# Projections inside the dense aggregation passes, and maximum passes that gather every column

**Profiler page.** One profiled execution on the slowest core, in us unless ns is written; L12 is line 12 of the kernel. 1 busy time (PEld: TensorE's weight loads), 2 busy tenths in 40 slices (PEclk: granted clock), 3 DMA queues, 4 the chain that ended last, 5 costly groups with the idle time before them and its releaser, 6 DMA issues.

```text
span 7378.5 us, 94064 instructions
## 1 busy us (share of the span) xinstructions
PE 4972.3 (67%) x33737; PEld 4036.4 (55%) x33737; DVE 3673.9 (50%) x5899; ACT 885.9 (12%) x1264; POOL 3729.3 (51%) x3139
## 2 busy tenths in 40 slices
PE   1444598979766666666666556666666666639596
PEld 1444598979744444444444344444444444439595
DVE  4777412131255565556565555656565656551413
ACT  1999001010100000000000000000000000000000
POOL 4033000000067777777777777777777777730000
PEclk9855798979678888888888768888888888869697
DMA  1123231313122322233233223322232323223132
GB/s 55 68 73 83 83 136 68 139 48 139 35 70 82 87 85 84 83 86 85 83 85 84 75 65 85 86 82 85 84 87 82 86 82 87 79 77 129 57 128 68
DMA packets 266782, 621.07 MB, mean 84 GB/s; under 512 B 102015, under 2 KB 129887, under 8 KB 266734
## 3 DMA queue, kind: packets, MB, share of 16 engines
q1 hardware_dynamic: 166094, 468.53, 19.2%
q0 software_dynamic: 100640, 151.96, 8.6%
HBM read 415.28 MB, written 205.04 MB: 84 GB/s over the span
## 4 chain that ended last, share of the span: by engine, by line
POOL 41%; PE 19%; issue 14%; DVE 7%; DMA 2%; ACT 1%; POOLq 0%; DVEq 0%; ACTq 0%
POOL edge_and_blocks L558 40%; PE ps L771 16%; PE ps L803 2%; DVE edge_and_blocks L1125 2%; DMA edge_and_blocks<-table,idx_stage 2%; DVE edge_and_blocks L1120 1%; POOL agg_sb L558 1%; PE ps L797 1%; ACT nodeT L680 0%; DVE g_sum L1257 0%; DMA table<-agg_sb 0%; DVE h_sb L1165 0%; DVE tmp_sb L1164 0%; DVE group_var L1167 0%; DVE group_mean L1162 0%
## 5 line engine op out<-in xcount | busy, mean ns | idle before, releaser
L558 POOL DMA_INDIRECT edge_and_blocks<-table,idx_stage x2842 | 3408.3, 1199 | 2288.4 <-DMA table<-agg_sb 1422.9
L771 PE MATMUL ps<-edge_and_blocks 128*128 128x288 bf16 x12005 | 1484.4, 288 | 241.8 <-DVE col L1212 111.8
L831 PE MATMUL ps<-tmp_sb,edge_and_blocks 128*128 128x288 bf16 x9408 | 1530.7, 334 | 125.0 <-DVE edge_and_blocks L1109 82.8
L771 PEld LDWEIGHTS ps<-edge_and_blocks 128*128 128x128 fp8e4 x12005 | 1475.0, 146 | 250.9 <-issue 242.7
L831 PEld LDWEIGHTS ps<-tmp_sb,edge_and_blocks 128*128 128x128 bf16 x9408 | 1061.1, 114 | 572.9 <-issue 161.4
L1125 DVE SCALAR_TENSOR_TENSOR edge_and_blocks<-edge_and_blocks,keep_stage 128x96 f32<-128x96 f32 x3136 | 1007.9, 321 | 110.6
L1073 DVE TENSOR_TENSOR edge_and_blocks<-pick_row,node_code 128x6272 bf16<-128x6272 int16 x298 | 1011.8, 3423 | 87.0 <-DVE edge_and_blocks L1125 57.9
L819 PE MATMUL ps<-ident,edge_and_blocks 128*128 128x128 f32 x784 | 193.6, 393 | 1155.9 <-DMA edge_and_blocks<-edge_tail 1155.9
L1115 DVE COPY idx_stage<-src_sb 128x16 int32 x196 | 36.3, 185 | 1545.8 <-DMA edge_and_blocks<-table,idx_stage 1545.3
L819 PEld LDWEIGHTS ps<-ident,edge_and_blocks 128*128 128x128 f32 x784 | 124.0, 195 | 1215.9 <-issue 787.7
L1048 DVE TENSOR_REDUCE part_sum<-ps 128x96 f32<-128x288 f32 x245 | 112.0, 457 | 1270.2 <-PE ps L771 1270.2
(11 more groups left out here) (206 smaller groups left out, 2302.8 us busy)
## 6 DMA issues: line engine op xcount, KB each, us to landing
edge_and_blocks<-adjacency SPq DMA_DIRECT2D x245, 784.0 KB, 4.3
running<-edge_and_blocks SPq DMA_DIRECT2D x200, 768.0 KB, 4.0
edge_and_blocks<-table,idx_stage POOLq DMA_INDIRECT x2842, 2.4
edge_and_blocks<-in_edge_attr SPq DMA_DIRECT2D x196, 224.0 KB
adjacency<-edge_and_blocks SPq DMA_DIRECT2D x49, 784.0 KB
pick_row<-picked SPq DMA_DIRECT2D x198, 64.0 KB, 3.3
edge_and_blocks<-in_edge_attr SPq DMA_DIRECT2D x196, 30.0 KB
table<-agg_sb SPq DMA_DIRECT2D x2, 2352.0 KB, 10.0
```

Of the source, the lines that this page charges most:

```text
L558: pool.indirect_dma_start(to, None, frm, bass.IndirectOffsetOnAxis(ap=idx, axis=0)).then_inc(done, 16)
L771: last = pe.matmul(ps[:, b, 0:PARTS * D], a_buf[:, buf, :, t], parts[:, t, :, :].rearrange("p k f -> p (k f)"), start=(t == 0), stop=(t == ...
L831: last = pe.matmul(ps_pick[p], hot[:, p, t, :], rows.rearrange("p k f -> p (k f)"), start=(t == 0), stop=(t == TILES - 1))
```

**Old kernel.**

| what | value |
|---|---|
| measured, median of 3 runs | 7389.22 us (7383.36 to 7393.8) |
| profiled execution | 7380.33 us, span 7378.5 us |
| busy share of the span | PE 67%, PEld 55%, DVE 50%, ACT 12%, POOL 51% |
| chain that ended last, by engine | POOL 41%, PE 19%, issue 14%, DVE 7% |
| second dense pass (1209.0 to 1506.5 us) | PE busy 297.13 us, granted clock 0.99 |
| first maximum pass, main part (2118 to 4230 us) | 2112 us, POOL busy 1669.08, DVE 1236.82, PE 1411.23, clock 0.83 |
| second maximum pass, main part (4320 to 6465 us) | 2145 us, POOL busy 1700.31, DVE 1267.93, PE 1433.05, clock 0.83 |
| graph norms (6917 to 6984, 7310 to 7378 us) | 67 and 68 us |

**Computes.**

```python
edge_index = jnp.stack([src, dst])
h = jnp.maximum(_layernorm(x), 0.0); x = x + _L0(h)   # two SAGE layers
h = jnp.maximum(_layernorm(x), 0.0); x = x + _L1(h)   # one SAGE layer
h = jnp.maximum(_layernorm(x), 0.0); x = x + _L2(h)   # two maximum layers
h = jnp.maximum(_layernorm(x), 0.0); x = x + _L3(h)   # two GCN layers with graph norm
# SAGE:    segment_sum(h[src], dst) / max(count, 1) @ W_l + b + h @ W_r
# maximum: m = x[src] @ W_msg + edge_attr @ W_edge
#          leaky_relu(where(isneginf(segment_max(m, dst)), 0, ..) + x @ W_root + b)
# GCN:     segment_sum((x @ W)[src], dst) + b, then graph norm over nodes, relu, + identity
```

**Change tried.** When the counts fit, the program runs another list of stages, in which the sum and its projection are one stage. After the sums of a tile, TensorE transposes the tile before it and projects the one before that; ScalarE copies a tile at a time; VectorE takes a group of seven products after the second tile of the next group, and goes on with norm and split there. The parts of the second pass lie over `agg` and `tmp`. The first four dense passes begin with 42 of 49 blocks for their first four tiles, as soon as six groups of parts are there. The maximum passes gather all 32 columns of a step; the one-hot matrices, their products, the split of the features and the rows of picked indices are gone.

```diff
+FUSED = [
+    ("setup",),
+    ("norm", "norm parts"),
+    ("fused", "mean", [("agg", "L0_gnn_W1_l"), ("h", "L0_gnn_W1_r")], "relu", "h2", "parts"),
+    ("fused", "mean", [("agg", "L0_gnn_W2_l"), ("h2", "L0_gnn_W2_r")], "add", "x", "norm parts"),
+    ("fused", "mean", [("h", "L1_gnn_W_self"), ("agg", "L1_gnn_W_neigh")], "add", "x", "norm"),
...
+    ("fused", None, [("agg", "L3_gnn_W1")], "copy", "agg2", ""),
+    ("graphnorm", 0, "h", "h2"),
+    ("fused", None, [("agg", "L3_gnn_W2")], "copy", "agg2", ""),
+    ("graphnorm", 1, "h2", "x"),
+]
+EARLY = (0, 1, 2, 3)
...
@@ tensor
+                def turn_tile(q, g, b):
+                    pe.wait_ge(tile_reduced, tile_at(q, g, b) + TILES * n + 1)
+                    if len(names) == 2:
+                        pe.wait_ge(tile_staged, tile_at(q, g, b) + TILES * n + 1)
+                    wait_from_one(pe, tile_lhs_ready, q * GROUP, g * GROUP + b + TILES * n)
+                    for j in range(len(names)):
+                        last = pe.transpose(ps_turned[:, j, :], node_stage[:, j, b, :], ident[:, :])
+                    last.then_inc(tile_turned, 1)
+                def project_tile(q, g, b):
+                    pe.wait_ge(tile_lhs_ready, tile_at(q, g, b) + TILES * n + 1)
+                    wait_from_one(pe, group_taken, q, g + GROUPS * n)
+                    for j, (_, w) in enumerate(operands):
+                        last = pe.matmul(ps_product[:, b, :], nodeT[:, j, b, :], w_all[:, WEIGHTS.index(w), :],
+                                         start=(j == 0), stop=(j == len(names) - 1))
+                    last.then_inc(tile_projected, 1)
+                def group(q, g):
                     for b in range(GROUP):
...
+                        sum_tile(q, g, b)
+                        if b >= 1:
+                            turn_tile(q, g, b - 1)
+                        elif g:
+                            turn_tile(q, g - 1, GROUP - 1)
+                        if b >= 2:
+                            project_tile(q, g, b - 2)
+                        elif g:
+                            project_tile(q, g - 1, GROUP - 2 + b)
+                def first_group():
+                    pe.wait_ge(parts_ready, GROUPS * n + GROUPS - 1)
+                    for b in range(A_BUFS):
+                        wait_for_tile(0, 0, b)
+                        sum_blocks(b, 0, TILES - GROUP)
+                    pe.wait_ge(parts_ready, GROUPS * n + GROUPS)
+                    for b in range(A_BUFS):
+                        sum_blocks(b, TILES - GROUP, TILES)
...
@@ gpsimd, edge_pass
-                        for s in slots[hf]:
+                        for s in range(HALF):
                             gather(msg[:, hf, s, :], table, idx_stage[:, hf, s:s + 1], q["gathered"][n][hf])
@@ vector, edge_pass
-                            for p in range(len(PICKED[hf])):
-                                uses = PICK_HALVES[p]
-                                dve.wait_ge(pick_ready[p], r * uses + uses * STEPS * n + hf + 1)
-                                if p == 0:
-                                    make_hot(p, 1 - hf)
-                                dve.tensor_reduce(msg[:, hf, PICKED[hf][p], :],
-                                                  ps_pick[p].rearrange("p (k f) -> p f k", k=PARTS),
-                                                  AX.X, ALU.add).then_inc(pick_read[p], 1)
@@ vector, fused pass
+                def group(q, g):
                     for b in range(GROUP):
...
+                        reduce_tile(q, g, b)
+                        if g and b == 1:
+                            take_products(q)
```

More of the change, by code:

```diff
@@ L359, in build @@
         edge_used = sem("edge_used")
[L360 to L364, removed]
         root_staged = sem("root_staged")
@@ L413, in build, with tile_at, wait_from_one @@
         LAST_N = N - LAST * P
+        def tile_at(q, g, b):
+            return q * GROUP + (g * GROUP + b)
+        def wait_from_one(engine, what, q, n):
+            if not isinstance(q, int) or q + n > 0:
+                engine.wait_ge(what, q + n)
         block = ctx.enter_context(nc.Block())
@@ L497, in _, with fused_pass @@
             store_blocks(6, WIN_GROUPS)
+            def fused_pass(n):
+                with sp.Fori(0, GROUPS) as r:
+                    for b in range(GROUP):
+                        uses = len(range(b % A_BUFS, GROUP, A_BUFS))
+                        sp.wait_ge(a_used[b % A_BUFS], r * uses + uses * GROUPS * n + b // A_BUFS + 1)
+                        sp.dma_start(a_buf[:, b % A_BUFS, :, :].rearrange("p n t -> p (n t)").bitcast(bf16),
+                                     adjacency[bass.ds(r * GROUP + b, 1), :, :].rearrange("a p n -> (a p) n")
+                                     ).then_inc(a_loaded[b % A_BUFS], 16)
@@ new lines, in sum_pass, with max_pass @@
+            def sum_pass(q, n, source):
+                sp.dma_start(by_tile(table), node_tile[source][:, :, :]).then_inc(q["table_stored"], 16)
+                with sp.Fori(0, STEPS) as r:
+                    for hf in range(2):
+                        store_running(r, hf, q, n)
+            def max_pass(q, n, source):
+                sp.dma_start(by_tile(table), node_tile[source][:, :, :]).then_inc(q["table_stored"], 16)
+                for hf in range(2):
+                    load_attributes(0, hf)
+                with sp.Fori(0, STEPS - 1) as r:
+                    for hf in range(2):
+                        store_running(r, hf, q, n)
+                        sp.wait_ge(ea_turned[hf], r + STEPS * n + 1)
+                        load_attributes(r + 1, hf)
+                for hf in range(2):
+                    store_running(STEPS - 1, hf, q, n)
@@ L499, in _, with run_stages @@
+            def run_stages(stages):
+                for i, k, stage in numbered(stages):
+                    if stage[0] == "fused":
+                        fused_pass(k)
+                    elif stage[0] == "edges":
+                        sp.wait_ge(stage_done, i)
+                        (sum_pass if stage[2] == "sum" else max_pass)(sets[stage[2]], k, stage[1])
+                sp.wait_ge(stage_done, len(stages))
             sp.wait_ge(ok_ready, 1)
             dense = sp.value_load(ok_i[0:1, 0:1], min_val=0, max_val=1)
[L501 to L538, removed]
@@ L539, in _ @@
-            sp.wait_ge(stage_done, len(STAGES))
+            with sp.If(dense):
+                run_stages(FUSED)
+            with sp.Else():
+                run_stages(STAGES)
             sp.dma_start(by_tile(out[0:LAST * P, :]), x[:, 0:LAST, :]).then_inc(out_stored, 16)
@@ L605, in _, with run_stages @@
             dense = pool.value_load(ok_i[0:1, 0:1], min_val=0, max_val=1)
[L606 to L614, removed]
+            def run_stages(stages):
+                for _, k, stage in numbered(stages):
+                    if stage[0] == "edges":
+                        edge_pass(sets[stage[2]], k)
+            with pool.If(dense):
+                run_stages(FUSED)
+            with pool.Else():
+                run_stages(STAGES)
         @block.scalar
@@ new lines, in fused_pass, with stage_tile, copy_turned @@
+            def fused_pass(n, stage, roots):
+                operands, then = stage[2], stage[5]
+                names = [name for name, _ in operands]
+                def stage_tile(q, g, b):
+                    j = 1 - names.index("agg")
+                    wait_from_one(act, tile_turned, q * GROUP, g * GROUP + b + TILES * n - 6)
+                    act.copy(node_stage[:, j, b, :], node_tile[names[j]][:, bass.ds(tile_at(q, g, b), 1), :]
+                             .rearrange("p t f -> p (t f)")).then_inc(tile_staged, 1)
+                def copy_turned(q, g, b):
+                    act.wait_ge(tile_turned, tile_at(q, g, b) + TILES * n + 1)
+                    wait_from_one(act, tile_projected, q * GROUP, g * GROUP + b + TILES * n - 6)
+                    act.copy(nodeT[0:D, 0:len(names), b, :], ps_turned[:, 0:len(names), :]
+                             ).then_inc(tile_lhs_ready, 1)
+                def group(q, g):
+                    for b in range(GROUP):
+                        if len(names) == 2:
+                            stage_tile(q, g, b)
+                        if b:
+                            copy_turned(q, g, b - 1)
+                        elif g:
+                            copy_turned(q, g - 1, GROUP - 1)
+                        if g and b == 1 and "norm" in then:
+                            group_root(q, roots)
+                group(0, 0)
+                with act.Fori(0, GROUPS - 1) as q:
+                    group(q, 1)
+                copy_turned(GROUPS - 1, 0, GROUP - 1)
+                if "norm" in then:
+                    group_root(GROUPS - 1, roots)
@@ new lines, in run_stages, with stage_group, copy_turned @@
+            def run_stages(stages):
+                roots = 0
+                for i, k, stage in numbered(stages):
```

(179 more changed lines are left out.)

504 lines of the change are left out of this document (181 added, 323 removed).

**Forecast.** The prediction took GpSimd's gathers to bound the maximum passes and TensorE the dense passes. From 7389 us it took 350 and 165, giving 6874, then 6865 us for the setup's lost picking work; range 6790 to 6940.

**After the run.** The edit saved 7.5% of the run time.

The kernel after the change takes 6830.92 us (median of 4 runs, 6825.27 to 6832.86) against 7386.29 us before in the same comparison: a ratio of 0.9249, 95% interval 0.9233 to 0.9265, or 555 us less. The forecast was 6865 us with a range of 6790 to 6940, so it held.

What follows compares the result with a forecast made beforehand.

Steps and rivals of the forecast that it cites:

- The main cause: Maximum passes: VectorE's one-hot comparisons stretch three or four gathers a step to 3.0 to 3.7 us; removing them ends that.
- Its rival: Maximum passes: long gathers come from GpSimd or its queue; 47.8 us a step, about 7665 us; slower by over 0.2%: 0.03.
- the maximum term: Maximum passes: 350 us off the path, from shorter steps and from splits and comparisons removed ahead of the two loops.
- The steps: Maximum passes: 32 gathers at 1.25 us take 40.0 us, 3.3 us less in 98 steps, about 325 us.
- the missing splits and comparisons ahead of the loops: Ahead of the two maximum loops: they slowed the first gathers; their removal saves about 25 us more.
- The dense term: Dense passes: fused projections and the early start end passes sooner, about 165 us together.
- the three passes with two operands: Dense passes with a two-operand projection behind them: each ends some 45 us earlier when fused.
- The work on the path: Dense passes: fused transposes and products stay on TensorE's path, 67 us a pass at low clock, perhaps 45 at higher.
- the early start: Dense passes: it covers the drain of the last group, counted within the 165 us.
- The two passes with one operand: Dense passes with one operand: each ends some 15 us earlier when fused.
- the setup's lost picking work: Setup: the picking work dropped there lowers the forecast from 6874 to 6865 us.

**Why the prediction was right.**

**The main cause, right.** Most of the 555 us comes from the maximum passes: changed alone, they are worth 315 us (7068.5 us against 7383.4). They run faster with three more gathers a step because a long VectorE instruction that reads two tensors of SBUF holds up an indirect gather of GpSimd that begins under it, until it ends. The one-hot comparisons were such instructions, 3.42 us each and three a step. Put back alone, with nobody reading their result, they make the kernel 711 us slower (7541.6 us) and stretch gathers from 0.94 to between 3.1 and 4.0 us. Additions of two float32 tensors, as long, cost 755 us; reductions of one tensor, as long, cost 3 us, which is nothing. That the reductions also write little is not the reason: in the kernel before, a cast of 1632 elements, which reads one tensor and writes it in full in 1.85 us, left its gather at 0.94 us, and a subtraction of as many elements in 1.86 us stretched its gather to 2.23. The prediction read the cause from the overlap of long gathers and comparisons, and from a sum: 29 gathers at 1.25 us are 36.2 us, the step lasted 43.31. Its rival, that GpSimd or its queue was slow by itself and 32 gathers would take 47.8 us a step, is refuted: the step lasts 40.01 us, forecast 40.0.

The Trainium skill, "SBUF — State Buffer", section "Who interferes with whom", says of the port that the two engines share: "A DVE instruction with two SBUF inputs contends with a GpSimd instruction that reads SBUF", and that one with at most one SBUF input, outside the faster two-port modes, does not. This case agrees with both halves, by the 755 and the 3 us; the gathers take their indices from a tensor in SBUF, but that it is this read that waits is not shown. The same section tells of a probe in which `tensor_tensor`, the form of the comparisons and additions here, did not stall a DMA; for the indirect gathers here it did, and the measurement decides.

**The size of the maximum term, 350 us, was a little too high.** The traces show 307 us. The steps gave what was forecast, 98 x 3.30 = 323 us, and the missing splits and comparisons ahead of the loops some 30, forecast 25. What the sum did not have is a pause of 1.8 us after every 112 gathers, which the kernel before does not have. GpSimd idled 947.5 us in 3109 places before, 0.305 us each; at that rate 3393 places would be 1034 us, and the trace has 1080.5, so the pauses cost 46 us. With the three columns left out (14 and 15 gathers in a half in place of 16) they vanish and the kernel takes 6416.8 us.

**The dense term, 165 us, was too low.** The traces show 245 us, and 238 us lie between the kernel with only the maximum passes changed and the full change. The mechanism was right: transposes and projections stay on TensorE's path, at the clock of the dense pass, and the waits of the separate stage go. The size was not worked out: a stage of 108.5 us that leaves 45 us of work in the pass would save 63.5, but the sum took 45 for each of the three passes with two operands, without a reason. They saved 38, 72 and 63 us (the last without the projection of the messages), 173 in place of 135; the first saved less, as its separate stage was shorter, 81 us from its last product to the next pass, not 109. The work on the path was put too high as well, at 45 us a pass, from 67 at the lower level: it is 0.64 us a tile, 31 us. The same work took 1.36 us a tile in a stretch at a granted clock of 0.53 and takes 0.64 at 0.99; part of the saving is given back by the early start, below. The two passes with one operand saved 42 us in place of 30; a tile there comes every 6.31 us, 0.31 more than its products, 15 us in all. Two smaller gains were not in the sum: the projection of the messages, unchanged in code, fell from 39.6 to 29.8 us, its granted clock being 0.87 in place of 0.50 and the products of its later groups taking 1.80 us in place of 3.30; and the first and fourth dense passes begin 9 and 12 us earlier.

**The early start** was taken to cover the drain of the last group. It is worth 20 us by the run without it (6851.2 us), some 60% of the 34 us that the trace let one expect from the earlier first products. The rest goes back inside the passes, which take 5 to 9 us longer with it: four tiles end together, so their buffers come free together, the fifth tile waits 2.0 us for its load, and the transposes of the four wait one after the other for ScalarE, 0.55 us at a time. The 9 us that the prediction took off for the setup's lost picking work come from the early start too: without it the first dense product begins 834.9 us into the execution, against 832.6 before the change; with it, at 823.9. The picking work in the setup was not on the path.

The two errors, 43 us too much and 80 too little, partly cancel. That is luck and not a sharper reading, and it is why the sum came within 34 us.

**What to carry to other kernels.**

When GpSimd's gathers set the pace, look for single long ones among equal ones and at what VectorE ran under them: a long instruction with two SBUF inputs costs GpSimd most of its length (711 us for 294 comparisons of 3.42 us, 2.4 us each), while one with a single input may be free (3 us for 294 reductions of 3.55 us). Work that was moved off a bottleneck can slow it more than it relieves it; here picking 3 of 32 columns on other engines saved 3.75 us of gathers a step and cost 7. A float32 stage in which TensorE waits between groups at the lower clock (busy 65 of 108.5 us, granted clock 0.53) is worth weaving into a busy pass, and its cost there is then to be reckoned from the busy pass's clock (0.99: 31 us).

**What the runs showed of the hardware that was not expected.**

- A cast that reads one tensor can hold a gather up too: one of 3072 elements in 1.76 us did both times that a gather began under it (1.77 and 1.64 us in place of 0.94), one of 1632 elements in 1.85 us did not, in four cases. What parts them was not tested.
- Short two-input instructions of VectorE do little harm: sixteen scans of about 0.32 us run back to back in each half, and the longest gather beside them is 1039 ns.
- After every 112 indirect gathers, in halves of 16, GpSimd pauses 1.8 us longer than the usual 0.30 (2.07 in the row shown); with halves of 14 and 15 there is no such pause among 2842 gathers. The pauses stay at every 112th gather also where held-up gathers make the steps 47 us long, so with halves of 16 they go by count and not by time. The cause is open.
